# The first query head's projections placed among those of keys and values while the input is normalised, in a fused attention and mixture kernel

## What was changed

Stage 0 now runs keys, values and first query head's unit for each group, so 12 units (the weights of all 12 blocks resident) stand in the first phase, and 12 query units behind it. The transposes of a following group are spread over three units, one step of 8 every 6 matmuls, where it was every 4. The four whole-tile buffers become seven half-tile buffers, since the 12 blocks and three small `qtmp` buffers need room: the queries of groups 0 to 2 go to `qtmp` first and are copied to their place by GpSimd when the last tile is transposed. Each weight block is asked for when a further half tile (not a whole one) has landed. The moments of the ropes on VectorE and of the value copies on ScalarE follow the new order.

```diff
 def stage_units(k):
     q = [(k, "Q", h, g) for h in range(4) for g in GQ]
     if k == 0:
-        return [(k, c, 0, g) for g in range(NG) for c in "KV"] + q
+        return [(k, c, 0, g) for g in range(NG) for c in "KVQ"] + q[4:]
     return q + [(k, c, 0, g) for c in "KV" for g in range(NG)]
...
 FINAL_UNIT = {hd: max(n for n, u in enumerate(UNITS) if u[:3] == hd) for hd in HEADS}
 NBLK = 4 * len(HEADS)
+NW0 = 12
+
 def ropes_ready(k, g):
...
 def blk_slot(b):
-    return b if b < 8 else (b - 8) % 7
+    return b if b < NW0 else (b - NW0) % 7
+
+
+def blk_before(b):
+
+    return b - NW0 if b < NW0 + 7 else b - 7
 def blk_fill(b):
...
     for par in range(2):
         for g in range(1, NG):
             qslot[(par, g)] = at(f"q{par}_{g}", 2048, BF16, XQ + 4096 * (1 + 3 * par + g - 1))
-    stage_off = [XQ, XQ + 16384, 3 * 32768, 3 * 32768 + 16384]
-    xs = [at(f"xs{i}", D, F32, o) for i, o in enumerate(stage_off)]
-    xsn = [at(f"xsn{i}", 2 * D, BF16, o) for i, o in enumerate(stage_off)]
+    HB = [XQ, XQ + 8192, XQ + 16384] + [3 * 32768 + 8192 * i for i in range(4)]
+    xs = [at(f"xs{i}", 2048, F32, o) for i, o in enumerate(HB)]
+    xsn = [at(f"xsn{i}", 4096, BF16, o) for i, o in enumerate(HB)]
+    qtmp = [at(f"qtmp{g}", 512, BF16, XQ + 24576 + 1024 * g) for g in range(NG - 1)]
     ering = [at(f"e{i}", 512, BF16, EO + 1024 * i) for i in range(4)]
     kt = at("kt", S, BF16, KO)
     vt = at("vt", S, BF16, KO + 4096)
     cost = at("cost_sb", S, F32, TO)
     sint = at("sint_sb", S, F32, TO + 8192)
-    wblk = [at(f"wb{i}", 1024, BF16, WR + 2048 * i if i < 7 else ES) for i in range(8)]
+    wblk = [at(f"wb{i}", 1024, BF16, o) for i, o in enumerate(
+        [WR + 2048 * i for i in range(7)] + [ES, ES + 2048, RC, EO, EO + 2048])]
     esum = [at(f"esum{i}", 512, F32R, ES + 2048 * i) for i in range(3)]
     esumf = [t[:, :].bitcast(F32) for t in esum]
     rcp = [at(f"rcp{i}", 512, F32, ES + 2048 * i) for i in range(3)]
...
     s_cos = [sem(f"cos{g}_in") for g in range(NG)]
     s_sin = [sem(f"sin{g}_in") for g in range(NG)]
     s_awr, s_bcat = sem("awr_in"), sem("bcat_in")
-    s_xlo = [sem(f"x{i}_low_in") for i in range(4)]
-    s_xhi = [sem(f"x{i}_high_in") for i in range(4)]
-    s_w = [sem(f"w{i}_in") for i in range(8)]
+    s_x = [sem(f"x{i}_in") for i in range(7)]
+    s_q0 = sem("q0_moved")
+    s_w = [sem(f"w{i}_in") for i in range(NW0)]
     s_conv = [sem(f"wo_kept{i}") for i in range(4)]
     s_aod = [sem(f"ao{g}_kept") for g in range(NG)]
     s_aol = [sem(f"ao{i}_in") for i in range(2)]
...
         return xnT[:, (g * NCH + q * 8) * 512:(g * NCH + q * 8 + 8) * 512].rearrange(
             "p (a t) -> p a t", t=512)[:, :, jl * 128:(jl + 1) * 128]
-    def x_fill(n):
-        return (n % 4, n // 4 + 1) if n < 12 else ((0, 4), (1, 4), (3, 4), (0, 5))[n - 12]
+    LAST8 = (0, 1, 2, 5, 6, 0, 1, 2)
+
+    def hb_of(m):
+
+        return LAST8[m - 24] if m >= 24 else m % 7
+
+    def hb_before(m):
+        return max([x for x in range(m) if hb_of(x) == hb_of(m)], default=-1)
+
+    def hb_fill(m):
+        return sum(1 for x in range(m + 1) if hb_of(x) == hb_of(m))
     def xs_half(n, half):
-
-
-        col = 6144 if n == 14 and not half else 4096 * half
-        return xsn[x_fill(n)[0]][:, col:col + 2048]
-
-    def act_half(n):
-
-        return 1 if n == 14 else 0
+        return xsn[hb_of(2 * n + half)][:, 0:2048]
+
+    def xs_in(n, half):
+        return xs[hb_of(2 * n + half)]
     GATE_OPS = 18
     def tensor_program(e):
         def tile_transposes(n, q):
             src = xs_half(n, q // 2)
-            if q // 2 == act_half(n):
-                e.wait_ge(s_xna, n + 1)
-            else:
-                e.wait_ge(s_xnp, n + 1)
+            e.wait_ge(s_xnp if q // 2 else s_xna, n + 1)
             if n and q < by_dve(n - 1):
                 e.wait_ge(s_evd, evacs_dve(n - 1) + q + 1)
             elif n:
...
             g, jl = divmod(j, 4)
             if tp % 4 == 0 and i == 0:
                 e.wait_ge(s_rope, ropes_ready(k, g))
+                if k == 0 and g < NG - 1:
+                    e.wait_ge(s_q0, g + 1)
             if step >= 2:
                 e.wait_ge(s_ex, step - 1)
             nc.tensor.matmul(heads4(sbank[step % 2]), kt[:, i * 128:(i + 1) * 128],
...
                     m.then_inc(s_blk, 1)
                 for s in at_mm.get(ci, ()):
                     tick(ka, s)
-                if ci % 4 == 3 and n < 6:
-                    tile_transposes(4 + 2 * n + ci // 16, ci % 16 // 4)
+                if n < 9 and (n % 3 * NCH + ci) % 6 == 5:
+                    no = (n % 3 * NCH + ci) // 6
+                    tile_transposes(4 * (n // 3 + 1) + no // 4, no % 4)
                 if ci == 15 and n and UNITS[n - 1][1] == "V":
                     v_transposes(n - 1)
...
     def scalar_program(e):
         def normalise(n):
             p = n % 2
-            b = x_fill(n)[0]
             e.wait_ge(s_ag, n + 1)
             nc.scalar.activation(lnv[p], agg[p][:, 1:2], AF.Ln,
                                  bias=cvals[:, 0:1]).then_inc(s_ln1, 1)
...
             e.wait_ge(s_nm, n + 1)
             nc.scalar.activation(negmr[p], nmean[p], AF.Identity, scale=rstd[p]).then_inc(s_rs, 1)
             e.wait_ge(s_rs, n + 1)
-            a = act_half(n)
-            nc.scalar.activation(xs_half(n, a), xs[b][:, a * 2048:(a + 1) * 2048], AF.Identity,
+            nc.scalar.activation(xs_half(n, 0), xs_in(n, 0)[:, :], AF.Identity,
                                  bias=negmr[p], scale=rstd[p]).then_inc(s_xna, 1)
         def evac_xnT(n):
...
             normalise(n)
             if n:
                 evac_xnT(n - 1)
+            if n in (7, 11, 15):
+                evac_vT(UNIT_NO[(0, "V", 0, (n - 7) // 4)])
             if n in (8, 12):
-                evac_vT(UNIT_NO[(0, "V", 0, (n - 8) // 4)])
-            if n in (9, 13):
-                evac_v(UNIT_NO[(0, "V", 0, (n - 9) // 4)])
+                evac_v(UNIT_NO[(0, "V", 0, (n - 8) // 4)])
         evac_xnT(NT - 1)
-        evac_vT(UNIT_NO[(0, "V", 0, 2)])
         evac_v(UNIT_NO[(0, "V", 0, 2)])
         evac_vT(UNIT_NO[(0, "V", 0, 3)])
-        for n in range(8, NU):
+        evac_v(UNIT_NO[(0, "V", 0, 3)])
+        for n in range(12, NU):
             k, a, b = unit_ticks(n)
             half = (a + b) // 2
             for s in range(a, half):
...
     def vector_program(e):
         def stats(n):
             p = n % 2
-            b, fill = x_fill(n)
-            e.wait_ge(s_xlo[b], 16 * fill)
             if n:
                 e.wait_ge(s_ag, n)
-            for su in range(8):
-                if su == 4:
-                    e.wait_ge(s_xhi[b], 16 * fill)
-                nc.vector.bn_stats(bst[:, 6 * su:6 * (su + 1)],
-                                   xs[b][:, 512 * su:512 * (su + 1)]).then_inc(s_bn, 1)
+            for half in range(2):
+                m = 2 * n + half
+                e.wait_ge(s_x[hb_of(m)], 16 * hb_fill(m))
+                for su in range(4 * half, 4 * half + 4):
+                    nc.vector.bn_stats(bst[:, 6 * su:6 * (su + 1)],
+                                       xs_in(n, half)[:, 512 * (su % 4):512 * (su % 4 + 1)]
+                                       ).then_inc(s_bn, 1)
             e.wait_ge(s_bn, 8 * (n + 1))
             if n >= 2:
                 e.wait_ge(s_rs, n - 1)
...
                 e.wait_ge(s_rope, no)
             if k == 0 and c == "K" and g:
                 e.wait_ge(s_vtp, g)
-            elif (k == 0 and hh == 0 and g == GQ[0]) or (k and c == "Q" and hh == 0 and g == GQ[0]):
-                e.wait_ge(s_vtp, 4 * k if k else 4)
+            elif k == 0 and c == "Q" and hh == 0:
+                e.wait_ge(s_vtp, g + 1)
+            elif k and c == "Q" and hh == 0 and g == GQ[0]:
+                e.wait_ge(s_vtp, 4 * k)
             nc.vector.tensor_tensor(tb[0][:, :], pbank[n % 2], cost[:, c0:c0 + 512],
                                     OP.mult).then_inc(s_rr, 1)
...
                 dst = kt[:, c0:c0 + 512]
                 if k:
                     e.wait_ge(s_sc, k * NSTEP)
+            elif k == 0 and hh == 0 and g < NG - 1:
+                dst = qtmp[g][:, :]
             else:
                 dst = qhead(k, g, hh)
+                if k == 0 or (k == 1 and g == NG - 1):
+                    e.wait_ge(s_q0, NG - 1)
                 if g == 0 and k:
                     e.wait_ge(s_aod[0], 16 * k)
                 elif g and k >= 2:
...
             if n:
                 for q in range(by_dve(n - 1)):
                     evac_xnT(n - 1, q)
-            if n in (6, 10, 15):
+            if n in (7, 10, 14):
                 rope(UNIT_NO[(0, "K", 0, (n - 6) // 4)])
+            if n in (9, 12):
+                rope(UNIT_NO[(0, "Q", 0, (n - 8) // 4)])
         for q in range(by_dve(NT - 1)):
             evac_xnT(NT - 1, q)
+        rope(UNIT_NO[(0, "Q", 0, 2)])
         rope(UNIT_NO[(0, "K", 0, 3)])
+        rope(UNIT_NO[(0, "Q", 0, 3)])
```

(47 more changed lines are left out.)

## The computation

```python
# x: (8, 2048, 4096) float32, one (2048, 4096) slice per core
def attn(x, Wq, Wk, Wv, Wo):          # 32 query heads, 8 key/value heads, head size 128
    q, k, v = heads(x @ Wq), heads(x @ Wk), heads(x @ Wv)
    q, k = rope(q), rope(k)
    a = softmax(where(causal, q @ k.T / sqrt(128), -inf)) @ v   # 4 query heads share k and v
    return merge(a) @ Wo
def ffn(x, A, B, Wr):                 # 4 experts of rank 16, top 2
    gates = softmax(top2(x @ Wr.T))
    return sum_e(gates[e] * 1.0 * (x @ A[e].T) @ B[e])
x = x + attn(layernorm(x), Wq, Wk, Wv, Wo)
x = x + ffn(layernorm(x), A, B, Wr)
```

## The kernel as it stood

| | before |
|---|---|
| time, median of 3 runs | 2950.61 us |
| profiled execution, its own time | 2953.22 us |
| its span, slowest core | 2951.7 us (cores 2946.2 to 2951.7) |
| TensorE matmul busy | 2842.5 us, 96% of the span |
| VectorE, ScalarE, GpSimd busy | 1534.7, 1190.7, 361.9 us |
| mean granted TensorE clock | 0.983 |

### Profiler output for the unedited kernel

How to read it: one execution, slowest core, us unless ns; L and a number is a source line. 1 busy time by engine, 2 the same in 40 slices (tenths; PEclk the granted TensorE clock), 3 DMA queues, 4 the chain that set the end, 5 groups by cost and what they waited for, 6 DMA issues and landing times.

```text
span 2951.7 us, 45499 instructions; the slowest of 8 cores (2946.2 to 2951.7 us)
## 1 busy us (share of the span) xinstructions
PE 2842.5 (96%) x13556; PEld 1299.7 (44%) x13556; DVE 1534.7 (52%) x2513; ACT 1190.7 (40%) x1670; POOL 361.9 (12%) x466
## 2 busy tenths in 40 slices
PE   3799999999999999999999999999999999999996
PEld 2444444444444444444444444344444444444442
DVE  5823873773675575476476377255524114213314
ACT  4711761762762663574475375255510001001000
POOL 2210001011111111101100000011111111111110
PEclk7999999999999999999999999999999999999997
DMA  9733356455655636545642222353359658656754
GB/s 270 244 40 43 44 62 72 65 65 65 72 62 55 85 42 69 63 65 65 69 68 40 36 37 44 122 193 140 136 177 301 214 184 263 245 191 212 242 191 147
DMA packets 112626, 354.36 MB, mean 120 GB/s; under 512 B 12808, under 2 KB 12808, under 8 KB 91400
## 3 DMA queue, kind: packets, MB, share of 16 engines
q1 hardware_dynamic: 66024, 266.45, 26.4%
q0 software_dynamic: 46368, 85.00, 25.7%
HBM read 388.14 MB, written 81.79 MB: 159 GB/s over the span
## 4 chain that ended last, share of the span: by engine, by line
PE 92%; DMA 3%; DVE 2%; issue 1%; ACT 1%; SPq 0%; DVEq 0%; POOLq 0%; ACTq 0%
PE bank L498 44%; PE bank L527 29%; PE bank L363 8%; PE bank L347 8%; DMA xs<-x 2%; PE bank L371 1%; PE bank L433 1%; DMA out<-h 1%; PE bank L334 1%; DVE bst L719 1%; DMA wo<-wos 0%; DVE h L930 0%; PE bank L423 0%; ACT xsn L574 0%; PE bank L391 0%
## 5 line engine op out<-in xcount | busy, mean ns | idle before, releaser
L498 PE MATMUL bank<-xnT,wb 128*128 128x512 bf16 x6144 | 1505.6, 380 | 15.3 <-ACT xnT L580 15.3
L608 ACT ACTIVATE e<-bank,small 128x512 bf16<-128x512 f32 x1088 | 841.5, 776 | 548.1 <-PE bank L347 483.7
L498 PEld LDWEIGHTS bank<-xnT,wb 128*128 128x128 bf16 x6144 | 598.9, 98 | 713.3 <-issue 23.0
L527 PE MATMUL bank<-aoT,wo 128*128 128x512 bf16 x3584 | 841.5, 380 | 0.8 <-DMA wo<-wos 0.8
L811 DVE TENSOR_TENSOR esum<-esum,e 128x512 fp32r<-128x512 f32 x840 | 582.1, 693 | 224.5 <-ACT e L608 188.3
L527 PEld LDWEIGHTS bank<-aoT,wo 128*128 128x128 bf16 x3584 | 348.8, 98 | 419.0 <-issue 9.5
L363 PE MATMUL bank<-e,vt 128*128 128x512 bf16 x1088 | 414.7, 381 | 6.6 <-DVE q L819 3.2
L347 PE MATMUL bank<-q,kt 128*128 128x512 bf16 x1088 | 413.4, 380 | 3.0 <-DVE q L770 2.3
L635 ACT ACTIVATE sq<-d 128x512 f32<-128x512 bf16 x124 | 77.8, 627 | 649.7 <-DVE d L858 649.7
L1104 POOL DMA_DIRECT2D wb<-wqkv x192 | 102.6, 534 | 1578.6 <-PE bank L498 1543.7
L832 DVE TENSOR_TENSOR h<-bank,h 128x512 f32<-128x512 f32 x128 | 88.0, 688 | 399.7 <-PE bank L527 398.9
(11 more groups left out here) (84 smaller groups left out, 1075.3 us busy)
## 6 DMA issues: line engine op xcount, KB each, us to landing
wo<-wos SPq DMA_DIRECT2D x128, 1024.0 KB, 5.0
wb<-wqkv POOLq DMA_DIRECT2D x192, 256.0 KB, 10.3
xs<-x SPq DMA_DIRECT2D x32, 1024.0 KB, 18.0
wos<-wo POOLq DMA_DIRECT2D x128, 256.0 KB, 14.8
h<-xt SPq DMA_DIRECT2D x128, 256.0 KB, 5.2
out<-h SPq DMA_DIRECT2D x128, 256.0 KB, 9.1
aod<-q SPq DMA_DIRECT2D x28, 512.0 KB, 3.1
aoT<-aod SPq DMA_DIRECT2D x4, 3584.0 KB, 17.2
```

Of the source, the lines that this page charges most:

```text
L498: m = nc.tensor.matmul(heads4(pbank[n % 2]), wblk[blk_slot(b)][:, (ci % 8) * 128:(ci % 8 + 1) * 128], xchunk(g, ci), start=(ci == 0), stop ...
L527: m = nc.tensor.matmul(pbank[u % 2], wob[u % NW][:, ci * 128:(ci + 1) * 128], src, start=(ci == 0), stop=(ci == NCH - 1))
L608: nc.scalar.activation(ering[step % 4][:, :], sbank[step % 2], AF.Exp, bias=cvals[:, 3:4], scale=cvals[:, 2:3]).then_inc(s_ex, 1)
```

## Timing with the edit

Change in run time: +0.50%.

The changed kernel takes 2966.31 us, against 2950.51 us for the kernel before on the same chip: a ratio of 1.0050, 95% interval [1.0038, 1.0063]. It is 15.8 us slower, outside the range of 2932 to 2955 us.

A forecast was written before the change was run, and what follows sets the result against it. The first 153 us were taken as bound by input tile arrival and a TensorE order tying transposes to projection units. 20.6 minus 9 (later tiles) minus 3 (waits) gave about 8.5 us gained: 2942 us, range 2932 to 2955.

The forecast's parts named there:

- What TensorE finishes earlier comes off the end; 20.6 us move in front: After the last tile's transposes TensorE has no gap; moving three query units (96 matmuls) ahead removes 20.6 us there.
- Tile 4 starts 8 to 10 us later because more weight blocks come first: Early loads: four or five more weight blocks, 2.1 us each, precede tile 4 while transfer engines are full.
- Twelve tiles take 83.5 us, as long as the 84 us of now: First phase, TensorE: 24 matmuls beside a tile's 32 transposes, 7.0 us a tile, 83.5 us for twelve.
- The slack: TensorE's idle time in the twelve tiles' stretch, 17.8 us busy of 20; claimed to be used up.
- Ropes, the smaller ring and the clock: some 3 us: First phase: query units' waits for the keys' rope, seven half tiles and a clock below full add some 3 us.
- The strongest way to the other side: First phase: smaller ring and VectorE's ropes make tiles take 9 us instead of 7, 24 us more; kernel 2963 us.
- Slower: Whole kernel: the outcome that the change makes it slower, chance 0.10.

## Looking back

### Why the prediction was wrong

The main cause of the 15 us lost (2965.7 against 2950.5 us) is the ring of seven half buffers, above all the order in which it gives buffers to the last eight half tiles. With the ring alone put into the kernel before, and no unit moved, the kernel took 2967.4 us instead of 2949.8 us. With only that order altered in the changed kernel (5, 6, 0, 1, 2, 6, 0, 1 instead of 0, 1, 2, 5, 6, 0, 1, 2) it took 2956.1 us instead of 2965.7 us. Tile 12 was to be loaded into buffers that tiles 10 and 11 still held, while two others came free a whole tile earlier, and TensorE stood still for 11.4 us. Counted in half tiles, the shortest way from a load back to the use of its buffer that it waits for was 6 before the change and is 3 after it; with the altered order it is 4, and a further variant with four more buffers for the first sixteen half tiles, where it stays 4, took 2955.7 us, the same within 0.4 us.

The Trainium skill ("Perfetto Trace Analysis", Optimization Strategy) says that bubbles which repeat on the engine that should be full can mean too few buffers for the next tile; the trace agrees in part, with one such load starting at 134.8 us and one at 156.2 us, each right behind a transpose. But the gaps aren't equal, 11.4 us of TensorE behind the first and 1.6 and 2.0 us behind the second, and the same seven buffers in another order won back 9.6 us.

Point by point:

- "What TensorE finishes earlier comes off the end; 20.6 us move in front": held. The last transposes end 35.2 us later on the slowest core (153.3 to 188.5 us), 35.2 minus 20.6 is 14.6 us, against 15.2 us measured. (By the mean of the cores it is 33.2 minus 20.6, 12.6 us; the profiled execution of the kernel before was 2.7 us longer than its median.)
- "Tile 4 starts 8 to 10 us later because more weight blocks come first": the size was nearly right, 6.7 us (58.0 to 64.7 us in the mean of the cores). The ring alone didn't delay tile 4 (56.5 us). Leaving out the four new blocks' transfers, with the altered order kept, didn't move tile 4 either (65.1 us), but tile 8 by 4.9 us and the kernel by 7.0 us (2956.1 to 2949.0 us). So the four blocks are felt at tile 8; why tile 4 itself is late, the eight older blocks asked for at twice the pace being the likeliest, wasn't tried alone.
- "Twelve tiles take 83.5 us, as long as the 84 us of now": this is the step that failed, twice over. First a misreading: the load that lands at 62.4 us is tile 5's upper half, not tile 4's (the queue's issues, counted in order, show it), the transposes at 69.2 us are tile 5's too, and tile 4's start at 58.9 us on that core (58.0 us in the mean). The twelve tiles took 93.0 us before, not 84. Second, they take 119.5 us after, 36 us more than the sum of TensorE's own work. The slack was not used up: TensorE stood still for 25.9 of the 119.5 us, where it had been 21.7 of 93.0 us (mean of the cores, sum of the gaps before its instructions). The other 10 us are instructions that run slower than the sum took them, with the granted clock at 0.83 and 0.74 from 120 to 160 us: six matmuls take 2.72 us right behind the wait (150.83 us) and 1.29 us a little later (154.38 us). A sum of one engine's work is only a lower bound.
- "Ropes, the smaller ring and the clock: some 3 us": the mis-sized term. The ring by itself measured 17.6 us; the order of its last eight loads alone is 9.6 us. The clock made little difference between the two kernels, 1.8 us more of busy TensorE (2844.3 against 2842.5 us). The buffers still lost at the end, when the last group's tiles are written over them, cost about 4 us more of phase: with the last tiles written elsewhere the last transposes came 3.8 and 4.0 us earlier in two pairs of kernels.
- The strongest way to the other side, "the smaller ring and the ropes make each tile take 9 us, 2963 us", came close to what happened: 119.5 us for twelve tiles is 10.0 us a tile. "Slower" was given a chance of 0.10 in all. Its reason was only half right: it had the halves held longer by the spread transposes, but the ring costs as much (17.6 us) with the transposes placed as before the change. Neither the order of the last buffers in the diff nor how many tiles ahead each load could start had been counted through, which would have raised it.

The ledger of the 33.2 us by which the last transposes are later (mean of the cores): 9.2 us the order of the last eight, 5.2 us the transfers of the four blocks, about 4 us the buffers lost when the last group's tiles are written over them, and 14.8 us that remain in the kernel without all three (the last tiles are written over group 0's part of `xnT`, so that every half tile waits for the one seven before it, and the four blocks are filled with a constant; it has the same amount of work, but not the right values). Of these 14.8 us, 2.0 us stand at tile 8 already and 12.8 us come behind it, where 64 matmuls of 0.215 us, 13.8 us, had been added. So in the last two groups the moved units are paid almost in full even without the ring: only the unit of the first group found idle time of TensorE to fill. Behind tile 8 TensorE stands still for 10.4 us in that kernel and 11.0 us before the change, so hardly any of that idle time was filled. What keeps it there is open. The chain runs over VectorE, whose statistics and two ropes a group come to an estimated 31.2 us, against 27.8 us of TensorE; and up to 4.4 us are waits of TensorE for ScalarE's copies of the values, which the kernel before didn't have. Both are read from the traces, and no run isolated either.

### What to carry to other kernels

When buffers are made fewer or smaller, write down for each load which earlier use it waits for and how many tiles back that is; the smallest distance can matter more than the number of buffers (here the same seven in another order were worth 9.6 us), and a load sequence whose last part takes buffers in another order needs its own count. Work moved into a stretch where an engine waits is hidden only if it fits beside what paces the stretch; the engine's idle time there is a limit, not a promise (here it was 21.7 us before and 25.9 us after). Test the enabling part of a change (here the ring) by itself: its 17.6 us told more than the 15.2 us of the whole.

### What the runs showed of the hardware that had not been expected

GpSimd copies within SBUF hold up VectorE additions whose two inputs both lie in SBUF. In the variant whose last tiles are written over group 0's part of `xnT`, eight copies of [128, 2048] bf16 stand in stage 1. On core 0, GpSimd and then VectorE around three of them (start us, length us; GpSimd's times are rough):

```profile
359.33 1.90 POOL L1142 COPY xnT<-xnT 128x2048 bf16<-128x2048 bf16 x1
...
362.21 1.91 POOL L1142 COPY xnT<-xnT 128x2048 bf16<-128x2048 bf16 x1
...
365.09 1.91 POOL L1142 COPY xnT<-xnT 128x2048 bf16<-128x2048 bf16 x1
```

```profile
359.11 2.68 DVE L833 TENSOR_TENSOR esum<-esum,e 128x512 fp32r<-128x512 f32 x1 [0.58 <-ACT e L624]
...
362.55 0.69 DVE L841 TENSOR_TENSOR q<-bank,rcp 128x512 bf16<-128x512 f32 x1
363.16 1.52 DVE L833 TENSOR_TENSOR esum<-esum,e 128x512 fp32r<-128x512 f32 x1
...
365.42 2.13 DVE L833 TENSOR_TENSOR esum<-esum,e 128x512 fp32r<-128x512 f32 x1
367.48 2.69 DVE L792 TENSOR_TENSOR q<-t,t 128x512 bf16<-128x512 bf16 x1
```

The addition takes 2.68 us where 0.69 us is usual, and the rope's sum (beside a fourth copy, from 367.97 us) 2.69 instead of 0.42 us, while the product that has one input in PSUM (`bank`) stays at 0.69 us, though it starts inside a copy. The three additions end at 361.79, 364.68 and 367.55 us, each 0.55 or 0.56 us after the end of a copy (361.23, 364.12, 367.00 us), however early they began. So here they don't run at a lower rate; they stand still until the copy is over. The Trainium skill ("GPSIMD Engine Reference", Specifications) says that the two engines share SBUF interfaces and contend when VectorE has two SBUF inputs; the trace agrees.

It isn't small. With the four blocks' transfers left out in both, the kernel with these copies ended the phase 4.0 us earlier and finished 7.4 us later than the one without them (2956.5 against 2949.0 us), some 11 us for 8 copies of 1.9 us. The time is lost between 300 and 390 us, while the copies run. TensorE waits there for what VectorE delivers late: on core 0 2.5 and 3.1 us for the masked softmax weights (`e`), and 1.4 us more on ScalarE. These are 7.0 us; the kernel without the copies has none of the three. The rest comes with slower matmuls behind the waits (granted clock 0.94 from 340 to 400 us, where it is 1.00 without the copies).
